# Addresses from sorted keys in SBUF, chunks prepared three ahead, and a tail whose sums TensorE makes in PSUM

**Profiler page.** How to read it: one execution, slowest core, us unless ns; L and a number is a source line. 1 busy time by engine, 2 the same in 40 slices (tenths; PEclk the granted TensorE clock), 3 DMA queues, 4 the chain that set the end, 5 groups by cost and what they waited for, 6 DMA issues and landing times.

```text
span 2588.7 us, 29156 instructions
## 1 busy us (share of the span) xinstructions
PE 1219.9 (47%) x5733; PEld 1064.7 (41%) x5733; DVE 1715.4 (66%) x6933; ACT 656.1 (25%) x2151; POOL 1669.4 (64%) x1715
## 2 busy tenths in 40 slices
PE   5711455555555454565545434444543444454620
PEld 4511344544444444454434434434443443344610
DVE  9998776777678776576745645654554565455687
ACT  3300222322322232104223213212321321231115
POOL 1004777777777777763777777777777777776034
PEclk8655555556556556676666666665666666566665
DMA  3022222222222222231222222222222222222232
GB/s 129 1 101 51 52 54 54 54 53 54 54 54 54 53 63 55 55 127 44 56 55 55 56 54 55 55 55 55 55 55 54 55 55 55 54 54 80 73 93 78
DMA packets 92093, 156.61 MB, mean 60 GB/s; under 512 B 29177, under 2 KB 61285, under 8 KB 91415
## 3 DMA queue, kind: packets, MB, share of 16 engines
q0 software_dynamic: 53152, 110.66, 19.1%
q1 hardware_dynamic: 38040, 43.90, 5.0%
q10 hardware_dynamic: 732, 0.20, 0.0%
HBM read 134.36 MB, written 20.28 MB: 60 GB/s over the span
## 4 chain that ended last, share of the span: by engine, by line
POOL 55%; issue 21%; DVE 17%; PE 5%; DVEq 1%; DMA 0%; ACT 0%; ACTq 0%; POOLq 0%
POOL ring L564 55%; DVE nodes_sb L1139 5%; DVE first_keys L1030 3%; DVE first_keys L1031 3%; PE bank L852 2%; DVE spread L1134 1%; DVE shift L1256 1%; PE bank L833 1%; PE bank L822 1%; DVE ring L1238 1%; DVE stats L1244 1%; DMA ring<-node_table,gather_at 0%; PE bank L795 0%; DVE late_keys L1031 0%; DVE late_keys L1030 0%
## 5 line engine op out<-in xcount | busy, mean ns | idle before, releaser
L564 POOL DMA_INDIRECT ring<-node_table,gather_at x1661 | 1596.8, 961 | 561.4 <-issue 505.0
L852 PE MATMUL bank<-ring,spread 128*128 x3712 | 771.8, 381 | 406.6 <-DVE nodes_sb L1139 327.9
L852 PEld LDWEIGHTS bank<-ring,spread 128*128 128x128 f32 x3712 | 690.4, 282 | 481.7 <-issue 480.9
L1134 DVE TENSOR_SCALAR spread<-iota_row,places 128x128 f32<-128x128 f32 x1856 | 553.6, 299 | 369.9 <-PE bank L852 346.9
L1139 DVE SCALAR_TENSOR_TENSOR nodes_sb<-nodes_sb,drops,bank 128x130 f32 x1856 | 647.1, 349 | 5.4 <-issue 3.6
L651 ACT ACTIVATE ring<-ring,weights 128x129 f32<-128x129 f32 x1664 | 497.4, 394 | 3.3
L669 ACT ACTIVATE weights<-bank 128x40 f32<-128x40 f32 x42 | 8.6, 204 | 1026.5 <-PE bank L816 1026.5
L1104 DVE TENSOR_TENSOR_SCAN run_max<-pen,bank 40x128 f32<-40x128 f32 x42 | 17.3, 412 | 354.7 <-PE bank L802 354.7
L795 PE MATMUL bank<-ended,ones 40*128 40x40 f32 x376 | 87.5, 404 | 197.5 <-DVE ended L984 197.5
L795 PEld LDWEIGHTS bank<-ended,ones 40*128 40x128 f32 x376 | 81.9, 318 | 206.8 <-issue 206.8
L802 PE MATMUL bank<-ident,ring 128*40 128x128 f32 x42 | 16.1, 384 | 252.9 <-DMA ring<-node_table,gather_at 252.9
(11 more groups left out here) (162 smaller groups left out, 1070.5 us busy)
## 6 DMA issues: line engine op xcount, KB each, us to landing
ring<-node_table,gather_at POOLq DMA_INDIRECT x1661
ring<-kept_sums SPq DMA_DIRECT2D x14, 455.0 KB, 5.4
node_table<-ring SPq DMA_DIRECT2D x1, 6347.7 KB
nodes_sb<-in_x SPq DMA_DIRECT2D x10, 625.0 KB
kept_sums<-nodes_sb SPq DMA_DIRECT2D x2, 2600.0 KB, 8.3
ring<-in_x SPq DMA_DIRECT2D x10, 448.0 KB, 6.0
out<-ring SPq DMA_DIRECT2D x10, 448.0 KB
k<-sorted_keys SPq DMA_DIRECT2D x126, 20.0 KB
```

The lines of the kernel that those rows point to most:

```text
L564: pool.indirect_dma_start(out=chunk_rows[c % RING][:, t, :], out_offset=None, in_=table[:, :], in_offset=bass.IndirectOffsetOnAxis(ap=gath ...
L852: last = pe.matmul(tile_ps(slot), lhsT=spread[:, slot, :], rhs=ring[:, bass.ds(got[slot], ROW)], start=True, stop=True)
L1134: return dve.tensor_scalar(spread[:, slot, :], iota_row[:, :], places[r % 2][:, t:t + 1], None, ALU.is_equal)
```

**Old kernel.**

| what | before |
|---|---|
| time, median of 3 runs (lowest to highest) | 2586.03 us (2581.63 to 2586.87) |
| the profiled execution's own time / its span | 2590.55 us / 2588.7 us |
| VectorE, GpSimd, TensorE, ScalarE busy | 1715.4, 1669.4, 1219.9, 656.1 us |
| gathers on GpSimd (L564), 1,661 of them | 1596.8 us busy, 505.0 us idle between them |
| blanking copy on GpSimd (L555), one | 10.8 us |
| product of a group on GpSimd (L573), 14 of them | 1,686 ns each |
| chain that ended last | POOL 55%, issue 21%, DVE 17%, PE 5% |

**Task.**

```python
messages = x[col]                                  # col = dst
g = (messages @ W_gate.T + b_gate)[:, 0]
h = messages @ W_lin.T + b_lin
e = jnp.exp(g - segment_max(g, row)[row])          # row = src
attn = e / (segment_sum(e, row) + 1e-16)[row]
pooled = segment_sum(attn[:, None] * h, row)
out = layernorm(x + pooled @ W_out.T + b_out)      # over the 128 features
```

**Modification.** The sort of the second set no longer fills the first set's sort (42 short steps move behind it), and three groups of constants are set in the midst of the first sort. The blank sums are written by ScalarE in seven parts. The first chunk's addresses come from the sorted keys in SBUF (`read_first_dst`) as soon as the first group is sorted. Chunks are prepared three ahead, with one buffer for loaded keys in place of two. In the tail, the shares of the first 56 blocks are worked out in the last round; GpSimd scales the kept sums and the fresh sums; TensorE adds x, kept and fresh sums with an identity in PSUM, and the statistics and the normalisation read PSUM.

```diff
-SORT_AHEAD = 64
-FILL = 2
+SORT_AHEAD = 104
+PREPS = 3
+ROW_SETS = 5
+BLANKS = 7
+FINAL = ((0, 56), (56, BLOCKS))
 def prepared_in(r):
-    if r + 2 < FIRST_CHUNK[1] + 2:
+    if r + 2 < FIRST_CHUNK[1] + PREPS:
         return r + 2
     h, n = set_of_round(r)
-    c = FIRST_CHUNK[h] + n + 2
+    c = FIRST_CHUNK[h] + n + PREPS
 def sort_orders():
-    for steps in stretches(0):
-        ahead += steps + short[:FILL]
-        short = short[FILL:]
+    ahead += [step for steps in stretches(0) for step in steps]
...
 # GpSimd
-            pool.wait_ge(blank_row_ready, 2)
-            pool.tensor_copy(sums..., blank_row...).then_inc(sums_blank, 1)
-            pool.wait_ge(sums_blank, 1)
+            pool.wait_ge(sums_blank, BLANKS)
             for c in range(CHUNKS):
-                pool.wait_ge(prep_copied, c + 1)
+                pool.wait_ge(*((prep_copied, c + 1) if c > 0 else (first_dst_copied, 1)))
...
-            pool.wait_ge(dens_ready, 1)
             for g in range(GROUPS):
+                blocks = slice(g * GB, (g + 1) * GB)
+                pool.wait_ge(dens_ready, 1 if blocks.stop <= FINAL[0][1] else 2)
+                pool.wait_ge(tail_in[kept_load[g]], 16 * loads_in[kept_load[g]])
+                pool.tensor_tensor(kept_at[g][:, :, 1:WIDTH], kept_at[g][:, :, 1:WIDTH], kept_scale..., ALU.mult).then_inc(kept_scaled, 1)
                 if g >= Z:
-                    pool.wait_ge(out_ready, g - Z + 1)
+                    pool.wait_ge(x_mixed, g - Z + 1)
                 pool.tensor_tensor(mixed[g % Z], here[:, :, 1:WIDTH], fresh_scale..., ALU.mult).then_inc(pooled_ready, 1)
-                pool.wait_ge(pooled_ready, g + 1)
-                pool.wait_ge(x_mixed, g + 1)
-                pool.tensor_tensor(mixed[g % Z], mixed[g % Z], x_at[g], ALU.add).then_inc(resid_ready, 1)
 # TensorE, after the last round
+            for g in range(GROUPS):
+                pe.wait_ge(kept_scaled, g + 1)
+                if 2 <= g < Z:
+                    pe.wait_ge(sums_added, slots_upto(ROUNDS) + 2 * BATCH)
+                if g >= Z:
+                    pe.wait_ge(out_ready, g - Z + 1)
+                for ps, blocks in tail_banks(g):
+                    pe.matmul(ps, lhsT=ident[:, :], rhs=x_at[g][:, blocks, :], start=True, stop=False)
+                    pe.matmul(ps, lhsT=ident[:, :], rhs=kept_at[g][:, blocks, 1:WIDTH], start=False, stop=False)
+                pe.wait_ge(pooled_ready, g + 1)
+                for ps, blocks in tail_banks(g):
+                    last = pe.matmul(ps, lhsT=ident[:, :], rhs=mixed[g % Z][:, blocks, :], start=False, stop=True)
+                last.then_inc(x_mixed, 1)
 # VectorE
+            def read_first_dst():
+                after_last(0, 0)
+                dve.tensor_scalar(dst_r[:, :], rows[0][1][0:T, 0:P].bitcast(I32), DST_MASK, None, ALU.bitwise_and)
+                dve.drain()
+                dve.tensor_copy(dst_f[:, :], dst_r[:, :])
+                dve.drain().then_inc(first_dst_ready, 1)
...
-            def mix_x(g):
-                for c in range(GB):
-                    ins = dve.scalar_tensor_tensor(x_at[g][:, c, :], kept_at[g][:, c, 1:WIDTH], kept_scale[:, block:block + 1],
-                                                   x_at[g][:, c, :], ALU.mult, ALU.add)
             def measure(g):
-                for c in range(GB):
-                    dve.bn_stats(stats[:, c, :], mixed[g % Z][:, c, :])
+                dve.wait_ge(x_mixed, g + 1)
+                for ps, blocks in tail_banks(g):
+                    for c in range(blocks.start, blocks.stop):
+                        dve.bn_stats(stats[:, c, :], ps[:, c - blocks.start, :])
```

More of the change, by code:

```diff
@@ L103, in check_shapes @@
         assert n == 0 or lo >= n * T
+    assert FINAL[0][1] % GB == 0 and FINAL[0][1] <= (SET_ROUNDS[1] - 1) * T - SET_TILES[1] - 1
     assert BLOCKS % GB == 0 and GROUPS % 2 == 0 and all(batches_of(r) % 2 == 0 for r in range(ROUNDS))
@@ L299, in graph_attention @@
         eps_col = sb("eps_col", [P, 1])
-        k3 = [sb(f"k3_{k}", [T, 3, P], I32) for k in range(2)]
+        k3 = sb("k3", [T, 3, P], I32)
         node_f = sb("node_f", [T, 3, P])
@@ L305, in graph_attention @@
         prev_place_i, block_i = sb("prev_place_i", [T, 1], I32), sb("block_i", [T, 2], I32)
-        dst_f, tile_ends = sb("dst_f", [T, P]), [sb(f"tile_ends{k}", [T, 2]) for k in range(2)]
-        row_f = [sb(f"row_f{k}", [T, P]) for k in range(WINDOW)]
+        dst_f, tile_ends = sb("dst_f", [T, P]), [sb(f"tile_ends{k}", [T, 2]) for k in range(PREPS)]
+        row_f = [sb(f"row_f{k}", [T, P]) for k in range(ROW_SETS)]
         drop_x = [sb(f"drop_x{k}", [T, P]) for k in range(WINDOW)]
-        prev_place = [sb(f"prev_place{k}", [T, 1]) for k in range(2)]
+        prev_place = [sb(f"prev_place{k}", [T, 1]) for k in range(PREPS)]
         ends = sb("ends", [T, 2, WINDOW])
@@ L321, in graph_attention @@
         pe_at = [sb(f"pe_at{k}", [1, T], I32) for k in range(2)]
[L322 to L325, removed]
+        pen = [sb(f"pen{k}", [T, 2, P]) for k in range(PREPS)]
+        pen_tile = [sb(f"pen_tile{k}", [T, P]) for k in range(PREPS)]
+        goes_on = [sb(f"goes_on{k}", [T, 1]) for k in range(PREPS)]
+        gather_at = [sb(f"gather_at{k}", [P, T], I32) for k in range(PREPS)]
         drops = [sb(f"drops{k}", [P, T]) for k in range(2)]
-        tile_pen = [sb(f"tile_pen{k}", [1, T]) for k in range(2)]
+        tile_pen = [sb(f"tile_pen{k}", [1, T]) for k in range(PREPS)]
         run_max, run_max2, seg_max = sb("run_max", [T, P]), sb("run_max2", [T, P]), sb("seg_max", [T, P])
@@ L360, in graph_attention @@
         kept_den, kept_max = sb("kept_den", [P, BLOCKS]), sb("kept_max", [P, BLOCKS])
-        fresh_max, top_max, kept_scale, fresh_scale, inv_den, none = (
-            spread[:, :, :].rearrange("p a b -> p (a b)")[:, k * P:k * P + BLOCKS] for k in range(6))
+        fresh_max, top_max, kept_scale, fresh_scale = (buf[:, GB * FEAT:GB * FEAT + BLOCKS] for buf in late_keys)
+        none, inv_den = top_max, fresh_max
         stats = sb("stats", [P, GB, 6])
@@ L396, in graph_attention @@
         rows_chosen, places_ready, drops_chosen, drops_ready = sem("rows_chosen"), sem("places_ready"), sem("drops_chosen"), sem("drops_ready")
-        k3_loaded = [sem(f"k3_loaded{k}") for k in range(2)]
+        k3_loaded = sem("k3_loaded")
         k3_used = sem("k3_used")
         prep_done, prep_turned, prep_copied = sem("prep_done"), sem("prep_turned"), sem("prep_copied")
+        first_dst_ready, first_dst_turned, first_dst_copied = sem("first_dst_ready"), sem("first_dst_turned"), sem("first_dst_copied")
         rows_gathered = [sem(f"rows_gathered{k}") for k in range(RING)]
@@ L422, in table_upto, with tail_banks @@
             return min(len(BATCHES), 8 + n)
+        def tail_banks(g):
+            for k, blocks in enumerate((slice(0, 4), slice(4, GB))):
+                many = blocks.stop - blocks.start
+                yield end_bank[2 * (g % Z) + k][:, 0:many * FEAT].rearrange("p (c f) -> p c f", f=FEAT), blocks
         block = ctx.enter_context(nc.Block())
@@ L487, in _ @@
                 load_x(g, tail_in[0])
-            for c in range(2, FIRST_CHUNK[1]):
+            for c in range(1, FIRST_CHUNK[1]):
                 load_chunk(c)
@@ L628, in _ @@
                     build_table(b)
-            act.wait_ge(blank_loaded, 16)
-            act.activation(blank_row[:, 1:WIDTH], blank_row[:, 1:WIDTH], ACT.Copy, scale=TINY).then_inc(blank_row_ready, 1)
+                if table_upto(n) == len(BATCHES) and table_upto(n - 1) < len(BATCHES):
+                    act.wait_ge(blank_loaded, 16)
+                    act.activation(blank_row[:, 1:WIDTH], blank_row[:, 1:WIDTH], ACT.Copy, scale=TINY).then_inc(blank_row_ready, 1)
+                    act.wait_ge(blank_row_ready, 2)
+                    blank_from = n + 1
+                if table_upto(n) == len(BATCHES) and blank_from <= n < blank_from + BLANKS:
+                    many = BLOCKS // BLANKS
+                    at = (n - blank_from) * many * ROW
+                    act.activation(sums[:, at:at + many * ROW].rearrange("p (b w) -> p b w", w=ROW),
+                                   blank_row[:, :].unsqueeze(1).to_broadcast([P, many, ROW]), ACT.Copy).then_inc(sums_blank, 1)
             def copy_prep(c):
                 act.wait_ge(prep_turned, c + 1)
-                act.activation(gather_at[c % 2][:, :], prep_ps, ACT.Copy)
-                act.activation(tile_pen[c % 2][:, :], tile_pen_ps, ACT.Copy)
+                if c > 0:
+                    act.activation(gather_at[c % PREPS][:, :], prep_ps, ACT.Copy)
+                act.activation(tile_pen[c % PREPS][:, :], tile_pen_ps, ACT.Copy)
                 act.drain().then_inc(prep_copied, 1)
@@ L682, in _ @@
                         copy_turned(*step)
+                if r == ROUNDS - 1:
+                    share_sets(0)
                 if r == FIRST_ROUND[1] - 1:
@@ L699, in normalise @@
```

(124 more changed lines are left out.)

90 lines of the change are left out of this document (41 added, 49 removed).

**Estimate beforehand.** Time was taken as set in turn by VectorE's first sort, GpSimd's gathers, then a tail alternating VectorE and GpSimd: 2586 - 23 (head) - 47 (middle) - 27 (tail) = 2489 us, range 2455 to 2530.

**Effect.** Faster: a run takes 2.8% less time than it did.

The changed kernel takes 2511.27 us (median of 4 runs, 2507.28 to 2519.64) against 2586.45 us: the ratio is 0.9717, with a 95% interval of 0.9688 to 0.9747. That is 75 us less. The profiled execution took 2514.03 us with a span of 2512.2 us, 76.5 us under the span before.

The account below looks back on a forecast made before the run.

Parts of the forecast that it names:

- Head: Before the gathers: first gather near 190 instead of 231.5 us, GpSimd stalls at the third chunk, about 23 us of 40 kept.
- Middle: Seam of the two key sets: chunks prepared three ahead, ring buffer free, GpSimd's whole 47 us wait for addresses goes.
- Tail: After the gathers: about 5.5 us instead of 6.57 for each of 12 groups of seven blocks, 27 us less in all.
- the rate of the weight loads: Tail: TensorE's 3 x 896 columns a group, priced by eight weight loads in 0.97 us, take 5.0 us.
- the other price, 9.2 us: Tail: TensorE's 3 x 896 columns a group, priced by sixteen matmuls in 3.54 us, take 9.2 us.
- The two groups that were to go ahead in the last round: Tail: two of the 12 groups go ahead in the last round, within the 27 us less.
- Strongest way to be slower: Tail at low clock (9 us a group, 15 us lost), early chunks' preparation a round or more behind: 2600 us; slower 0.03.

**Why the prediction was right in its total and wrong in the middle.**

The change makes the kernel 75 us faster (2511.3 against 2586.45 us); 97 us, that is 2489 us, were forecast, with a range of 2455 to 2530. The main cause is that GpSimd's serial gathers, 1.26 us each and 1,661 of them, start sooner and wait less: of 76.5 us in the profiled executions, 54 are gained up to the last gather (23.3 before the third chunk's first gather, 30.8 behind it) and 22 net after it.

- *Head: about 23 of 40 us kept, because the third chunk is prepared only in the first round and VectorE has as much work ahead of that as before.* Right in size and in mechanism. The first gather starts 41.5 us sooner (231.5 to 190.0 us) and the third chunk 23.3 us sooner, because GpSimd then waits 18.3 us for addresses that VectorE makes only in the first round. The reason was tested: with 64 instead of 104 sort steps before that round, the wait was gone, the third chunk started another 20.7 us sooner and the kernel took 2499.65 us. With the 42 filler steps put back into the first sort, the first gather started 21.7 us later and the kernel took 2520.2 us, so those 21.7 us are worth at most about 9. Even so its third chunk started 15.0 us sooner than before, which is left for the other changes of the head (the blanking copy, the first addresses, the constants); none of them was put back alone. One part of the wait was not foreseen: with one buffer for loaded keys in place of two, VectorE stands idle for 10.14 us until the second chunk's keys are in (its timeline below). No run gave it a second buffer.

```profile
212.51 0.35 DVE L1002 TENSOR_SCALAR node_f<-k 40x384 int32<-40x384 int32 x1 [10.14 <-DMA k<-sorted_keys]
```

- *Middle: all 47 us of the wait for addresses go, and the ring buffer is free too.* This is the step that failed. The wait did go (46.9 us at the seam of the two key sets; 1.2 us are left a chunk later), but 20.6 us came back as a wait for a ring buffer, three chunks behind the old place; 25.7 us were kept. With preparation put back to two ahead and all else as changed, the kernel took 2539.1 us, so three ahead is worth 27.8 us, not 47. The prediction looked at the buffer of the next chunk alone. GpSimd gathers a chunk in about 50 us, into a ring of five, and a buffer is free again when a round on the other engines has used its chunk for the last time. From chunk 15's landing at 1026.9 us the rounds 15 to 22 follow each other without waiting for another chunk to land, at about 41 us for a full one, and only the middle of round 22 frees the buffer for chunk 21. GpSimd had gathered five chunks by then and stood still from 1277.0 to 1297.6 us. With the slots of rounds 16 to 22 cut to 8 columns a round became 3 us shorter, the wait fell to 5.5 us, and the stretch from the third chunk to the last gather fell by 12.0 us; the kernel's time, 2508.3 us, fell by 3 us only, in part because a gather held for 28.7 us made the third chunk 8.4 us late (seen in the profiled execution; the other three have no profile).
- *Tail: 27 us less, by 5.5 us a group.* The sum was off by little, 22.4 us, but by luck: two errors offset each other. A group takes 4.51 us, near the 5.0 that the rate of the weight loads had given (1.68 ns a column instead of 1.89; the other price, 9.2 us, came from matmuls at a granted clock of 0.55); TensorE runs without a gap at a granted clock of 1.00, which is 2.4 GHz (0.50 in the tail before, where it had nothing to do). From the last addition to the end 34.8 us are saved. Against that, the last round became 12.4 us longer, which the prediction had left out: GpSimd's multiplications for the first groups, begun in that round, hold VectorE's spreads (the matrices by which TensorE places a tile's rows) at 1.46 instead of 0.28 us. With GpSimd kept still until the sums were complete, that stretch took 103.9 instead of 112.7 us, so the hold is 8.8 of the 12.4 us. But the stretch behind it grew from 72.5 to 86.3 us, and the kernel took 2520.7 us: TensorE started its first group 4.4 us later against the last addition and at a lower clock, and the hold fell on VectorE's steps for the shares. So the early start costs 8.8 us and is worth 13.7. The two groups that were to go ahead in the last round came to half of one on TensorE, which began the first 2.4 us before the last addition. With the product that adds x left out the pitch fell to 3.28 us and the kernel took 2502.5 us: TensorE is what now sets the tail.
- *Strongest way to be slower: the low clock and preparation that falls behind.* Neither came, with one qualification. The clock rose, and preparation fell behind once, by 18.3 us, and caught up. What the low clock would have cost shows where TensorE had stood idle: with the product for x left out, a group of two products took 5.96 us at a granted clock of 0.51 and 3.0 us at 1.00.

On the hold the Trainium skill, SBUF, section "Who interferes with whom", says that a VectorE instruction in a two-port mode, or one with two inputs in SBUF beside a GpSimd instruction that reads SBUF, contends with GpSimd for a pair of ports that they share, and that whichever comes second is blocked until the other's instruction is through. The trace agrees: spreads of 0.28 us take 1.46 and end with GpSimd's 1.68 us multiplication. Which mode the spreads run in, no trace shows.

**What to carry to other kernels.**

Before counting a wait as won, look for the next resource that the freed engine will run into. Here an engine let go 46 us sooner met the ring of buffers three chunks on, and the pace of its consumers over the next eight rounds, not one buffer, gave the price. Work moved behind a point isn't gone if the next producer step waits behind it: an earlier start of 21.7 us was worth at most 9. And work begun early on GpSimd beside VectorE has a price on VectorE (8.8 us here, against 13.7 gained); judge it by the stretch it lies in and by the one that it empties.

**What the runs showed that was not expected.**

In two of the eight profiled executions one gather of the first two chunks took 28.66 and 28.85 us instead of 0.96, and in a third one 6.79 us. Each began while VectorE was in the long row of sort steps ahead of the first round, with no pause between its instructions. All three ended 0.9 to 1.3 us after the first tensor-by-scalar step that follows an unbroken stretch of exchanges (248.8 against 247.5 us, 246.2 against 245.3, 250.2 against 249.3), but the kernel after goes through the same row without a hold. The 18.3 us wait behind it swallows part of such a hold: the third chunk started only 7.1 and 8.4 us late. The kernel before shows none in its one profile. Why it happens in some executions and not in others was not tried; it may be part of why the changed kernel's four times spread over 12 us (2507.28 to 2519.64) where those of before spread over 5.5 in four runs and over 7.5 and 8.4 us in seven.
